# Three rounded products for each f32 product of the fractional transforms, the reversed transpose on VectorE, one more ScalarE eviction, and a third buffer for the mixing's rows

### What is the reference?

```python
x_0, x_05, x_1 = x[:, :32], x[:, 32:64], x[:, 64:]
# branch 0: gated 3x3 convolution
x_0 = _group_conv(x_0, conv0_w[None] * Y0[..., None, None], conv0_b, 1)
# branch 0.5: fractional Fourier transform (its angle from an MLP), gated 1x1 mixing of
# real and imaginary planes, inverse transform, magnitude
Fre = _frft2d(x_05, _frft_mat(H, alpha), _frft_mat(W, alpha))
Mix = _group_conv(jnp.concatenate([Fre.real, Fre.imag], axis=1), conv05_w[None] * Y[...], conv05_b, 0)
IFRFT = jnp.abs(_frft2d(Fre_out, _frft_mat(H, -alpha), _frft_mat(W, -alpha))) / (H * W)
# branch 1: real FFT, gated 1x1 mixing, inverse FFT
x_1 = jnp.fft.irfft2(jax.lax.complex(mix[:, :C0], mix[:, C0:]), s=(H, W))
# 3x3 convolution over all 96 channels, and the residual
out = conv2(jnp.concatenate([x_0, IFRFT, x_1], axis=1), conv2_w) + conv2_b
return x + out
```

### Which lines change?

Each f32 product of `transforms_in` and `transforms_out` becomes three products on `float32r` operands: high by high, high by low and low by high parts. The parts of the image are made by GpSimd (`split`), those of the matrices by VectorE once per image, the high part of the intermediate by ScalarE's copy and its low part by a VectorE subtraction (`low_t`). TensorE's second transpose with the reversing matrix is dropped; VectorE writes the reversed copy itself, in three copies instead of one. The odd rows of the first convolution are evicted by ScalarE, no longer by VectorE. `mixin` has three buffers instead of two, and its loads are issued four strips ahead instead of two. The arena grows from 19240 to 21288 elements per partition.

```diff
--- before.py
+++ after.py
@@ -30,6 +30,7 @@
 AHEAD = 4
 EARLY = 6
 WAYS = 4
+DEPTH = 3
 JOBS = 3
 UNITS = 9
 
@@ -193,19 +194,21 @@
         cur_fft = [sb(f"cur_fft{i}", [N, G]) for i in range(2)]
         cur_w0 = [sb(f"cur_w{i}", [N, 3, 2, G]) for i in range(2)]
         el = sb("el", [N, 2, N])
-        gmats = [sb(f"gmat{i}", [N, 3, N]) for i in range(2)]
-        tsb = sb("tsb", [N, 2, N])
+        ghi = [sb(f"ghi{i}", [N, 3, N], F32R) for i in range(2)]
+        glo = [sb(f"glo{i}", [N, 3, N], F32R) for i in range(2)]
+        xhi, xlo = sb("xhi", [N, N], F32R), sb("xlo", [N, N], F32R)
+        thi, tlo = sb("thi", [N, 2, N], F32R), sb("tlo", [N, 2, N], F32R)
         prow = sb("prow", [2, 2, 3, N])
         pimg = sb("pimg", [N, 4, N])
 
-        arena = sb("arena", [N, 19240])
...
@@ -434,6 +437,14 @@
 
             return isinstance(s, int) and s == which
 
+
+        def mix_slot(b):
+
+            return b // 2 % DEPTH
+
+        def mix_use(b):
+
+            return b // 2 // DEPTH + 1
 
         def slot_of(k):
             return k // 2
@@ -503,15 +514,15 @@
 
             def load_mixed(u):
                 n, s, _, k = place(u)
-                slot = k // 2
-                if u >= 4:
-                    sp.wait_ge(mix_ps, done(u - 3))
+                slot = mix_slot(u)
+                if u >= 2 * DEPTH:
+                    sp.wait_ge(mix_ps, done(u - 2 * DEPTH + 1))
                 sp.dma_start(mixin[slot][0:G], x_mix[n, :, :, bass.ds(s * PX, 2 * PX)])\
                   .then_inc(mix_in[slot], 16)
 
...
@@ -588,21 +600,22 @@
             def step(t):
                 n, s, g, k = place(t)
                 u, f = t + 2, t + 2 + S + AHEAD
-                strip_loads = k % 2 == 0 and 0 <= u < STEPS
+                later = t + 4
                 if t == -4:
                     sp.wait_ge(credited, 1)
+                if k % 2 == 0 and 0 <= later < STEPS:
+                    load_mixed(later)
+                    if later % S > 2:
+                        load_planes(later)
                 if k % 2 == 0 and 0 <= t + 4 < STEPS:
                     load_pixels(t + 4)
-                if strip_loads:
-                    load_mixed(u)
-                    if u % S:
-                        load_planes(u)
                 if k % 2 == 0:
                     if f < NS * S:
                         load_raw(f)
                     stats_ahead(t)
-                if strip_loads and u % S == 0:
+                if u % S == 0 and 0 <= u < STEPS:
                     load_planes(u)
+                    load_planes(u + 2)
                 tout = channel_out(t)
                 if tout is not None:
                     store_channel(*tout)
@@ -706,25 +719,28 @@
                 f = m * S + c
                 if c == 0:
                     pe.wait_ge(g_sb, done(m))
-                pe.wait_ge(raw_in[pair_slot(c)], pair_use(m, c) * 32)
-                pe.wait_ge(t_sb, before(f))
-                mm(ps_t[:, 0:2 * N], raw[pair_slot(c)][:, 0, c % 2, :], gmats[m % 2][:, 1:3, :],
-                   start=True, stop=True).then_inc(t_ps, 1)
+                pe.wait_ge(xs_sb, done(f))
+                pe.wait_ge(tl_sb, before(f))
+                mm(ps_t[:, 0:2 * N], xhi[:, :], ghi[m % 2][:, 1:3, :], start=True, stop=False)
+                mm(ps_t[:, 0:2 * N], xhi[:, :], glo[m % 2][:, 1:3, :], start=False, stop=False)
+                mm(ps_t[:, 0:2 * N], xlo[:, :], ghi[m % 2][:, 1:3, :], start=False, stop=True)\
+                    .then_inc(t_ps, 1)
 
             def transposes(m, c):
                 f, image = m * S + c, raw[pair_slot(c)][:, 1, c % 2, :]
                 pe.wait_ge(raw_in[pair_slot(c)], pair_use(m, c) * 32)
                 pe.wait_ge(ht_sb, before(f))
-                pe.transpose(ps_ht[:, 0:N], image, EYE)
-                pe.transpose(ps_ht[:, N:2 * N], image, FLIP).then_inc(ht_ps, 1)
+                pe.transpose(ps_ht[:, 0:N], image, EYE).then_inc(ht_ps, 1)
 
             def transforms_out(m, c):
                 f = m * S + c
-                pe.wait_ge(t_sb, done(f))
+                pe.wait_ge(tl_sb, done(f))
                 pe.wait_ge(y_sb, before(f))
                 for part in range(2):
-                    last = mm(ps_y[:, 0:2 * N], tsb[:, part, :], gmats[m % 2][:, 1 - part:3 - part, :],
-                              start=(part == 0), stop=(part == 1))
+                    high, low_part = (g[m % 2][:, 1 - part:3 - part, :] for g in (ghi, glo))
+                    mm(ps_y[:, 0:2 * N], thi[:, part, :], high, start=(part == 0), stop=False)
+                    mm(ps_y[:, 0:2 * N], thi[:, part, :], low_part, start=False, stop=False)
+                    last = mm(ps_y[:, 0:2 * N], tlo[:, part, :], high, start=False, stop=(part == 1))
                 last.then_inc(y_ps, 1)
 
             def conjugates_out(m, c):
@@ -736,14 +752,14 @@
                 pe.transpose(ps_h[:, N:2 * N], htsb[:, 1, :], FLIP).then_inc(h_ps, 1)
 
             def first_conv_and_mixes(n, s, g, k):
-                b, slot, here = n * S + s, slot_of(k), x0[(n * S + s) % 2]
+                b, slot, here = n * S + s, mix_slot(n * S + s), x0[(n * S + s) % 2]
                 px = slice(k % 2 * PX, (k % 2 + 1) * PX)
                 if s == 0:
                     pe.wait_ge(back_sb, done(n))
                 pe.wait_ge(x0_sb, done(b))
-                pe.wait_ge(mix_in[slot], uses(n, g) * 16)
-                pe.wait_ge(planes_in[slot], uses(n, g) * 48)
-                for evicted in (c0_sb, c0a_sb, sq_sb, fft_sb):
+                pe.wait_ge(mix_in[slot], mix_use(b) * 16)
+                pe.wait_ge(planes_in[slot], mix_use(b) * 48)
+                for evicted in (c0a_sb, sq_sb, fft_sb):
                     pe.wait_ge(evicted, before(b))
 
                 def conv_tap(dw):
@@ -966,7 +982,7 @@
                 f = m * S + c
                 act.wait_ge(t_ps, done(f))
                 act.wait_ge(y_ps, before(f))
-                act.activation(tsb[:, :, :], ps_t[:, 0:2 * N], ACT.Copy).then_inc(t_sb, 1)
+                act.activation(thi[:, :, :], ps_t[:, 0:2 * N], ACT.Copy).then_inc(th_sb, 1)
 
             def fft_strip(n, b, k):
                 act.wait_ge(win_sb, window_free(b))
@@ -993,8 +1009,11 @@
             def first_rows(b, k):
                 act.wait_ge(c0_ps, done(b))
                 act.wait_ge(win_sb, window_free(b))
-                act.activation(dr[0:G, k * ROWS:(k + 1) * ROWS:2, :], strip(ps_c0[0:G, 0:2 * N]), ACT.Identity,
-                               bias=b0c[0:G, 0:1]).then_inc(c0a_sb, 1)
+                for odd in range(2):
+                    op = act.activation(dr[0:G, k * ROWS + odd:(k + 1) * ROWS:2, :],
+                                        strip(ps_c0[odd * G:(odd + 1) * G, 0:2 * N]), ACT.Identity,
+                                        bias=b0c[0:G, 0:1])
+                op.then_inc(c0a_sb, 1)
 
             def step(t):
                 n, s, g, k = place(t)
@@ -1083,20 +1102,42 @@
                 if what is not None:
                     pool.wait_ge(px_sb, summed(what[1]) if what[0] is combine else stored(what[1]))
 
+            def split(m, c):
+
+                f, image = m * S + c, raw[pair_slot(c)][:, 0, c % 2, :]
+                pool.wait_ge(raw_in[pair_slot(c)], pair_use(m, c) * 32)
+                pool.wait_ge(t_ps, before(f))
+                pool.wait_ge(xs_sb, before(f))
+                pool.tensor_copy(xhi[:, :], image).then_inc(xh_sb, 1)
+                pool.wait_ge(xh_sb, done(f))
+                pool.tensor_tensor(xlo[:, :], image, xhi[:, :].bitcast(F32),
+                                   ALU.subtract).then_inc(xs_sb, 1)
+
             def step(t):
+                ahead = channel_in(t + 1)
+                if t < 0:
+                    split(*ahead)
+                    return
                 after_output(t)
+                if channel_in(t) is not None:
+                    pool.wait_ge(xs_sb, done(t - FIRST))
                 pool.wait_ge(sq_sb, done(t))
                 if t > 0:
                     pool.wait_ge(abs_sb, before(t))
                     pool.wait_ge(sum_sb, before(t))
                 pool.tensor_tensor(sq[G:2 * G, 0, :], sq[G:2 * G, 0, :], sq[G:2 * G, 1, :],
                                    ALU.add).then_inc(sum_sb, 1)
+                pool.wait_ge(sum_sb, done(t))
+                if ahead is not None:
+                    split(*ahead)
                 what = output_step(t)
                 if what is not None:
-                    pool.wait_ge(sum_sb, done(t))
+                    if ahead is not None:
+                        pool.wait_ge(xs_sb, done(t + 1 - FIRST))
                     what[0](*what[2])
 
-            steps(0, step)
+            split(0, 0)
+            steps(FIRST, step)
             for job in range(job_of(NS - 1, BATCHES - 2, 2), job_of(NS, 0, 0)):
                 g, lap = job // JOBS - (NS - 1) * BATCHES, job % JOBS
                 pool.wait_ge(px_sb, stored(job - 1))
```

(64 more changed lines are left out.)

### Where does the old version spend its time?

The page is one execution under the profiler, slowest core; times in us unless marked ns, Lnnn a source line. Parts: engine busy times, 40 slices in busy tenths (PEclk is TensorE's granted clock), DMA queues, the critical chain, the costliest instruction groups (busy, mean ns, idle before and its releaser), DMA issues. The chain is left out here.

```text
span 3650.2 us, 121464 instructions
## 1 busy us (share of the span) xinstructions
PE 3527.4 (97%) x45484; PEld 2279.9 (62%) x45484; DVE 2922.6 (80%) x7722; ACT 2690.2 (74%) x5850; POOL 1377.0 (38%) x904
## 2 busy tenths in 40 slices
PE   5899999999999999999999999999999999999877
PEld 4666666666666666666666666666666666666444
DVE  5578888787887878888788878878888788877776
ACT  3577777777777778777787777777777787777664
POOL 1033333334333434334343333343333343344444
PEclk9999999999999999999999999999999999999989
DMA  7898989889898998989889898998989889888654
GB/s 230 225 252 233 255 226 260 238 254 252 226 263 229 250 255 237 251 232 255 236 252 250 232 257 228 249 256 234 252 228 258 235 253 248 215 220 216 178 152 123
DMA packets 797750, 857.58 MB, mean 235 GB/s; under 512 B 63590, under 2 KB 661300, under 8 KB 797172
## 3 DMA queue, kind: packets, MB, share of 16 engines
q1 hardware_dynamic: 797172, 849.82, 84.2%
HBM read 576.81 MB, written 272.76 MB: 233 GB/s over the span
## 5 line engine op out<-in xcount | busy, mean ns | idle before, releaser
L781 PE MATMUL bank<-tb,u 96*32 96x256 f32 x27648 | 1610.7, 382 | 37.1 <-DVE arena L1317 36.8
L1092 POOL TENSOR_TENSOR arena<-arena 32x512 f32<-32x512 f32 x512 | 660.5, 1290 | 2202.3 <-ACT arena L961 2198.1
L781 PEld LDWEIGHTS bank<-tb,u 96*32 96x32 f32 x27648 | 853.6, 109 | 640.6 <-issue 81.0
L751 PE MATMUL bank<-arena,cur_w 128*32 128x256 f32 x6144 | 760.6, 382 | 36.5 <-issue 14.1
L996 ACT ACTIVATE dr<-bank,b0c 32x256 f32<-32x256 f32 x512 | 237.1, 463 | 672.9 <-PE bank L751 666.6
L1335 DVE SCALAR_TENSOR_TENSOR arena<-dr 96x256 f32<-96x256 f32 x513 | 433.8, 846 | 336.5 <-ACT dr L978 331.8
L751 PEld LDWEIGHTS bank<-arena,cur_w 128*32 128x32 f32 x6144 | 360.0, 110 | 327.5 <-issue 41.8
L758 PE MATMUL bank<-arena,cur_fft 128*32 128x512 f32 x1024 | 531.9, 601 | 0.0
L756 PE MATMUL bank<-arena,cur_freq 101*32 101x512 f32 x1024 | 531.9, 600 | 0.0
L726 PE MATMUL bank<-gmat,tsb 128*128 128x256 f32 x2048 | 529.3, 381 | 2.4 <-ACT arena L987 1.1
L1064 POOL TENSOR_TENSOR arena<-arena 128x1024 f32<-128x1024 f32 (+1 forms) x193 | 457.8, 2372 | 15.1
(11 more groups left out here) (153 smaller groups left out, 5422.4 us busy)
## 6 DMA issues: line engine op xcount, KB each, us to landing
planes<-arena SPq DMA_DIRECT2D x512, 320.0 KB, 4.9
arena<-planes SPq DMA_DIRECT2D x256, 384.0 KB
stat_raw<-in_x SPq DMA_DIRECT2D x182, 512.0 KB, 5.9
arena<-in_x SPq DMA_DIRECT2D x704, 128.0 KB, 4.7
arena<-in_x SPq DMA_DIRECT2D x176, 384.0 KB, 5.3
out<-arena SPq DMA_DIRECT2D x176, 384.0 KB, 4.8
arena<-in_x SPq DMA_DIRECT2D x256, 256.0 KB, 4.1
arena<-planes SPq DMA_DIRECT2D x256, 256.0 KB
```

Of the source, the lines that this page charges most:

```text
L751: last = mm(ps_c0[odd * G:(odd + 1) * G, 0:2 * N], cur_w0[n % 2][:, dw, odd, :], here[:, :, dw:dw + N], start=(dw == 0), stop=(dw == 2))
L781: last = mm(bank[j * G:(j + 1) * G, w * 2 * N:(w + 1) * 2 * N], u2[:, m, dw, third * G:(third + 1) * G], tb[:, g % 2, m, 2 * quarter:2 * q ...
L1092: pool.tensor_tensor(sq[G:2 * G, 0, :], sq[G:2 * G, 0, :], sq[G:2 * G, 1, :], ALU.add).then_inc(sum_sb, 1)
```

### How fast was the old version?

| | |
|---|---|
| median of 3 runs | 3655.03 us (3652.25 to 3655.64) |
| the profiled execution's own time | 3652.31 us |
| its span | 3650.2 us |
| TensorE busy | 3527.4 us, 97% |
| TensorE weight loads | 2279.9 us, 62% |
| VectorE busy | 2922.6 us, 80% |
| ScalarE busy | 2690.2 us, 74% |
| GpSimd busy | 1377.0 us, 38% |
| DMA | 857.58 MB, mean 235 GB/s |

### What did the forecast say?

TensorE was taken to bound the kernel; 0.41 to 0.5 us saved a strip, 210 to 255 us over 512 strips, gave about 3420 us, plus 40 us for the DMA engines: 3460 us, range 3400 to 3560 us.

### Faster or slower?

About level: a run takes 0.14% more time than it did.

The changed kernel took 3658.8 us (median of 20 runs, 3648.69 to 3670.98), the kernel before in the same comparison 3654.22 us (3651.22 to 3656.74). The ratio is 1.0014, with a 95% interval of 1.0008 to 1.002. The forecast was 3460 us.

The account below looks back on a forecast made before the run.

Parts of the forecast that it names:

- TensorE bounded the kernel before: TensorE in mid-run: busy in all of 428.00 us, 512 strips of about 6.85 us each, so its savings leave the end.
- The saving on TensorE's stream: Transforms of a strip: nine rounded products 1.0 us instead of 1.40 us, one transpose less; 0.41 to 0.5 us saved.
- VectorE gets to 5.8 us a strip and stays under the limit: VectorE per strip: 5.7 us, less a 475 ns eviction, plus a 410 ns subtraction and split copy; under 6.4 us.
- GpSimd has room: GpSimd, which takes on new work: claimed to have room, with no size given.
- The 40 us given back to the DMA engines: DMA engines, 0.93 to 0.97 busy mid-image: same bytes in less time, third buffer evens out partly; 40 us given back.
- ScalarE's additional eviction: ScalarE per strip: one 463 ns eviction on top of 5.3 us, staying under 6.4 us.

### Why was the prediction wrong?

**TensorE bounded the kernel before: right.** It was busy 855.38 of 856 us in mid-run, and cutting GpSimd's output additions in it left an image at 218.3 us against 218.5.

**The saving on TensorE's stream: right in kind, too large.** Forecast were 0.41 to 0.5 us a strip: nine rounded products at 0.11 us, half of an f32 product's recorded instruction, 1.0 us in place of 1.40 us, and a transpose. Nine of them took 1.18 us. They started every 0.12 us, and about 0.1 us came on top at the first of them. That 0.1 us stood in the 1.40 us of before as well (six records at 0.215 us are only 1.29 us), but the forecast left it out of its 1.0 us. With the transpose (0.11 us) the stream is 0.33 us shorter, 169 us over the 512 strips, against 210 to 255 us forecast.

**"VectorE gets to 5.8 us a strip and stays under the limit": this step failed, and it is the main one.** The forecast of VectorE's own work was about right: without GpSimd's output additions VectorE was busy 5.04 us a strip in the changed kernel and 5.07 us in the kernel before. But VectorE's time isn't only its own work. Instructions with two SBUF inputs stand still while GpSimd works: this was 0.59 us a strip before, already inside the 5.7 us from which the forecast started, and became 1.15 us. The change put GpSimd's split (0.85 us) between its addition of squares and the residual addition of 2.4 us, so that in the strip looked at the latter began with VectorE's windows instead of 0.98 us ahead of them. One window instruction of 0.28 us took 2.47 us, a later one 1.36 us under the next addition of squares, and TensorE then waited 1.61 us for the fold behind them. VectorE was busy 6.19 us of a strip of 6.84 us, with TensorE idle 0.28 us in it, 9 us in an image.

**The main cause, shown.** Half of what the shorter stream saved, more than went to any other single cause, was given back because TensorE came to wait for VectorE, which GpSimd's output additions held. With these two additions cut to one column the changed kernel took 3538.4 us, 118 us less; the kernel before, with the same cut, took 3617.3 us, 34 us less. The latter's gain lies at the end of the run; in mid-run an image lost 6.8 us in the changed kernel and 0.14 us in the kernel before. So 84 us are what the additions cost the changed kernel beyond what they cost the kernel before. Of that, 2.9 us an image, 40 us in all, hang on the split's place and time: 3615.7 us with the split cut to one column, 3612.8 us with the whole split moved ahead of the squares and its rows loaded first. The rest, about 4.0 us an image, remained in that last run though VectorE was held no longer than in the kernel before (0.53 us a strip against 0.59): a hold that was free under a full TensorE seems to cost time by itself once TensorE is relieved, though this was not taken apart further.

**The rough account, an estimate from these numbers.** The stream saved 169 us. The additions took 84 us of it. A start that is 12 us longer and the 4.4 us of an image in which TensorE stays idle even without the additions, 70 us in 16 images, took the rest. The sum comes to about zero, as measured, within 10 us.

**"GpSimd has room": true of its sum and of no use.** It was busy 38% before and 52% after. What matters is when it works.

**The 40 us given back to the DMA engines: the wrong place.** The forecast called these engines the real obstacle. At the same bytes the run without output additions moved 252 GB/s in mid-run against 243 and was 118 us faster, so their rate didn't bind at the speed that the changed kernel reached. Where a transfer did matter was an order of work: with the split moved ahead and the loads as they were, GpSimd waited 147 us of 856 for the images' rows and the kernel took 3858.3 us.

**ScalarE's additional eviction: not the cause.** ScalarE stayed under the limit, as forecast, at 5.63 us a strip. With the odd rows' eviction put back on VectorE the kernel took 3688.1 us, some 30 us more. As that run also loads VectorE, it doesn't show that the eviction costs nothing on ScalarE.

**The start was left out.** In the steps without strips, where TensorE, ScalarE and VectorE wait for each other in turn, the chain of a channel got the subtraction in addition, and the first strip's eviction came at 160.1 us instead of 151.0 us. The mark of the third image came 12.4 us later. That is paid once.

**What stays open.** About 4.4 us of TensorE's idle time an image remain without the output additions (17.8 of 856 us). Of these 17.8 us, 12.4 us lie in five waits of 1.5 to 3.2 us, 212 us apart, so once an image, ahead of the first convolution. The trace names no engine for them. The change left the loads of the planes for an image's first strips two strips ahead, because they need the last stored channel, so they are a candidate; no run tests it. How much of the 40 us of the run with the split moved is due to the order of the loads isn't separated either. The third buffer and the rounded products weren't tried alone.

### What carries over to other kernels?

When the bounding engine is relieved, look at what was slack before: a hold of 0.59 us a strip cost nothing under a full TensorE; grown to 1.15 us under a relieved one it cost 84 us, of which only some 40 us came back when its growth was undone. Don't judge GpSimd by its busy share: work added there pushes its later instructions onto VectorE's, and a VectorE mean well above that instruction's shortest time (904 against 278 ns) names the place. New GpSimd work belongs where VectorE is idle or reads PSUM, and its input has to be loaded earlier when it moves forward: with the split moved and the loads as they were the kernel took 3858.3 us, with the rows loaded first 3612.8 us. In a forecast, take an engine's busy time apart into own work and held time before adding to it.

### What did the runs show of the hardware?

A product on `float32r` operands with 128x128 weights and 256 columns took 0.12 us in a row of such products, against 2 x 0.215 us for an f32 product. The first of a group took some 0.1 us more behind the products of the mixing, in f32 and in `float32r` alike (0.22 us to the next start, and 0.54 us instead of 0.43 us for the first two f32 records). Nine rounded products in place of three f32 ones therefore took 1.18 us instead of 1.40 us, 0.22 us or 16% less, and no more.

A VectorE instruction with two SBUF inputs that began during a GpSimd addition ended just after it: one of 0.28 us took 2.47 us behind an addition of 128x1024. One with an input in PSUM wasn't held (23 begun under an addition of 128x512, each 0.41 or 0.42 us). The held time is recorded as busy time of VectorE.

VectorE's reversed copy of 127 columns from PSUM took 275 ns, as much as the forward copy of 128 columns (273 ns), and the copy of a single column 143 ns.
